# Attention over image positions: the maximum between the two additions of probabilities in each fourth unit

## The edit

In units with U % 4 = 0 VectorE ran both additions of unit U - 1 and then the maximum; now it runs the first addition, the maximum, then the second addition, the order of all other units. No operation is added, removed or resized.

```diff
                     if B.on(unit := U - 1, UNITS):
                         add_probs(B, unit, 0)
-                        if U % 4 == 0:
-                            add_probs(B, unit, 1)
                     if B.on(event := U + MAX0, UNITS):
                         head, it = divmod(event, IT)
                         if it % 4 == 0 and (v := at(64 * HEADS, 64 * head)) is not None:
                             dve.wait_ge(max_loaded[it // 4], v)
                         dve.wait_ge(s1_done, at(UNITS, event + 1))
                         maximum(it, s1[:])
-                    if U % 4 != 0 and B.on(unit := U - 1, UNITS):
+                    if B.on(unit := U - 1, UNITS):
                         add_probs(B, unit, 1)
```

## The program it belongs to

```python
B, C, H, W = x.shape                       # 16, 512, 32, 32
S = H * W; d_k = C // 8; scale = d_k ** -0.5
xr = x.reshape(B, C, S).transpose(0, 2, 1)
qkv = (xr @ w_qkv + b_qkv).reshape(B, S, 8, 3 * d_k)
q, k, v = jnp.split(qkv, 3, axis=-1)
attn = jnp.einsum('bihd,bjhd->bijh', q, k) * scale
attn = jax.nn.softmax(attn, axis=2)
out = jnp.einsum('bijh,bjhd->bihd', attn, v).reshape(B, S, C)
out = (out @ w_proj + b_proj).transpose(0, 2, 1).reshape(B, C, H, W) + x
```

## Baseline

| | |
|---|---|
| time, median of 3 runs | 516.31 us (lowest 515.18) |
| profiled execution | 514.0 us, span 511.9 us on its slowest core |
| spans of the 8 cores | 510.6 to 511.9 us |
| granted TensorE clock, all cores | 0.997 to 1.000 |
| PE (TensorE matmul) busy | 500.1 us, 98% |
| DVE (VectorE) busy | 425.3 us, 83% |
| POOL (GpSimd) busy | 377.0 us, 74% |
| ACT (ScalarE) busy | 372.9 us, 73% |
| share of the chain that ended last | PE 90%, DVE 3%, ACT 2%, DMA 2%, POOL 1% |

### One profiled run, no edit

One profiled execution on the slowest core, in us unless ns is written; L12 is line 12 of the kernel. 1 busy time (PEld: TensorE's weight loads), 2 busy tenths in 40 slices (PEclk: granted clock), 3 DMA queues, 4 the chain that ended last, 5 costly groups with the idle time before them and its releaser, 6 DMA issues.

```text
span 511.9 us, 7591 instructions; the slowest of 8 cores (510.6 to 511.9 us)
## 1 busy us (share of the span) xinstructions
PE 500.1 (98%) x2322; PEld 402.5 (79%) x2322; DVE 425.3 (83%) x547; ACT 372.9 (73%) x701; POOL 377.0 (74%) x294
## 2 busy tenths in 40 slices
PE   7999999999999998999999999999999999999997
PEld 5697868888888776788888888889888788777775
DVE  2568988989899898999789977888987888999764
ACT  3627887777787888877778667778777867788830
POOL 4738786778767899779677776687766887799850
PEclk9999999999999999999999999999999999999999
DMA  7965571505051363615155451525224161732114
GB/s 199 270 145 179 190 190 24 124 19 125 16 125 22 78 150 83 140 18 124 52 125 152 120 160 35 134 84 124 64 71 129 39 144 43 157 104 62 59 56 166
DMA packets 48502, 55.04 MB, mean 108 GB/s; under 512 B 28847, under 2 KB 30895, under 8 KB 48206
## 3 DMA queue, kind: packets, MB, share of 16 engines
q1 hardware_dynamic: 48462, 54.55, 41.6%
HBM read 20.91 MB, written 8.52 MB: 57 GB/s over the span
## 4 chain that ended last, share of the span: by engine, by line
PE 90%; DVE 3%; ACT 2%; DMA 2%; issue 1%; POOL 1%; SPq 1%; DVEq 0%; ACTq 0%
PE ps_g L503 20%; PE ps_o L550 11%; PE ps_o L552 11%; PE st_all L634 11%; PE st_all L632 11%; PE s L530 10%; PE ps_g L519 7%; DMA ring_all<-x_in 2%; PE st_all L503 2%; PE st_all L536 2%; PE st_all L537 1%; POOL p_hl L1101 1%; PE ps_o L519 1%; PE s L503 1%; PE acc L503 1%
## 5 line engine op out<-in xcount | busy, mean ns | idle before, releaser
L1101 POOL TENSOR_TENSOR p_hl<-p,p_hl 128x512 fp32r<-128x512 f32 x256 | 330.3, 1312 | 105.2 <-ACT p_hl L830 102.4
L827 ACT ACTIVATE p<-st_all 128x512 f32<-128x512 f32 x256 | 154.7, 604 | 84.0 <-PE st_all L634 62.9
L916 DVE TENSOR_REDUCE nm<-s 128x1 fp32r<-128x1024 f32 x125 | 152.1, 1217 | 39.2 <-PE s L530 36.7
L830 ACT ACTIVATE p_hl<-st_all 128x512 fp32r<-128x512 f32 x256 | 155.8, 608 | 0.0
L913 DVE TENSOR_TENSOR acc<-acc,p 128x512 f32<-128x512 f32 x192 | 132.7, 691 | 10.0 <-ACT p_hl L830 3.2
L550 PE MATMUL ps_o<-p_hl,v_hl 128*128 128x512 f32 x256 | 101.5, 396 | 1.6 <-POOL p_hl L1101 1.6
L632 PE MATMUL st_all<-q,k 128*128 128x512 f32 x256 | 100.1, 391 | 0.1
L552 PE MATMUL ps_o<-p_hl,v_hl 128*128 128x512 f32 x256 | 100.2, 391 | 0.0
L634 PE MATMUL st_all<-q,k 128*128 128x512 f32 x256 | 100.1, 391 | 0.0
L530 PE MATMUL s<-k,q 128*128 128x512 f32 x246 | 76.7, 393 | 1.7 <-DVE nm L916 1.7
L550 PEld LDWEIGHTS ps_o<-p_hl,v_hl 128*128 128x128 f32 x256 | 48.1, 188 | 19.9 <-POOL p_hl L1101 5.9
(11 more groups left out here) (155 smaller groups left out, 660.5 us busy)
## 6 DMA issues: line engine op xcount, KB each, us to landing
k<-qk_h SPq DMA_DIRECT2D x32, 256.0 KB, 4.1
ring_all<-x_in SPq DMA_DIRECT2D x16, 256.0 KB, 4.0
q<-qk_h SPq DMA_DIRECT2D x16, 256.0 KB, 3.8
q<-qk_l SPq DMA_DIRECT2D x16, 256.0 KB, 4.9
k<-qk_l SPq DMA_DIRECT2D x16, 256.0 KB, 5.0
q<-q SPq DMA_DIRECT2D x31, 128.0 KB, 4.9
rinv<-rinv_d SPq DMA_DIRECT2D x31, 128.0 KB, 2.9
wq_pair<-wq_d SPq DMA_DIRECT2D x6, 512.0 KB, 4.6
```

The costliest lines, as they stand in the source:

```text
L827: nc.scalar.activation(p[:, to, :], st[slot % RING][:], ACT.Exp, scale=SCALE)
L830: nc.scalar.activation(p_h[:, to, :], st[slot % RING][:], ACT.Exp, scale=SCALE).then_inc(st_free, 1)
L916: nc.vector.tensor_reduce(nm[:, it:it + 1], bank, AXX, ALU.max, negate=True).then_inc(max_done, 1)
L1101: nc.gpsimd.tensor_tensor(p_l[:, to, :], p[:, to, :], p_h[:, to, :].bitcast(f32), ALU.subtract).then_inc(pl_done, 1)
```

## Forecast, written ahead of the run

TensorE, busy 500.1 of 511.9 us, was taken to bound the kernel. With probably no gain from the earlier maximum and 2 us lost to the later copy, 516.3 + 2 gave about 518 us, predicted 518.0, range 515.0 to 523.5.

## On the chip

Run time went up by 1.4%.

The changed kernel takes 522.48 us (median of 8 runs, 521.09 to 523.22) against 515.18 us for the kernel before on the same chip: ratio 1.0136, 95% interval 1.0121 to 1.0152, or 7.0 us slower. Runs in a slower state, in which the cores of a die show a lower granted clock (565.42 us in one run here), are left out of every median and ratio. The time lies within the stated range, but the likeliest value, 518.0 us, allowed 2 us of loss where 7 came. The profiled execution took 521.09 us.

A forecast was written before the change was run, and what follows sets the result against it.

The forecast's parts named there:

- the stated range: Whole kernel: 515.0 to 523.5 us; chance 0.91 of a time within 2%, 0.08 of slower by over 2%.
- the likeliest value: Whole kernel: 516.3 us plus 2 us of loss, about 518 us.
- the resource and the mechanism: TensorE bounds the kernel, busy 500.1 of 511.9 us; no work is removed, only its waits get longer or shorter.
- the stall read for one place: Behind the copy at 206.96 us: a 1.22 us shift against 0.77 us of slack leaves TensorE a 0.45 us stall.
- nothing is gained by the earlier maximum: TensorE's waits for a maximum, 1.7 us in three places: gain at most that, probably nothing.
- the term of the sum for the late copy: ScalarE's copy of acc, up to 1.22 us later, delays exponentials and low parts: 2 us for all together.
- the 8 places: Copies where ScalarE already waits for the second addition, 6.2 us in all: full shift, 3.6 us as upper estimate.

## Afterwards

### Why the forecast loss was too small

**The cause.** The change puts VectorE's second addition, the last of a half (four units), behind the maximum. ScalarE's copy of the accumulator needs that addition, ScalarE works in order, and it has no gap between the copy and the next unit's exponentials. So the copy, VectorE's end of the half behind it, the exponentials and GpSimd's low parts all come late to TensorE, which was 98% busy and has little idle time to make up for it. With the copy alone made to wait for the maximum, and VectorE's order untouched, the kernel lost 2.0% (527.49 us against 517.22). With the new order and a constant copied in place of the accumulator, so that nothing waits for the addition, the loss was gone (516.63 us); the old order with that constant took 517.19 us.

**Right: the resource and the mechanism.** The forecast had TensorE's work unchanged and the time grow by its waiting, by way of the copy, the exponentials and the low parts. TensorE's busy time stayed (500.1 and 500.7 us), and the gaps between its matmuls grew from 11.6 to 17.8 us, most of all ahead of the weighted values, which take the low parts.

**Right by luck: the stall read for one place.** Behind ScalarE's copy at 206.96 us of the kernel before, a stall of 0.45 us of TensorE ahead of the next unit's weighted values was forecast, and 0.45 us stand there. But the copy came 1.41 us later and not 1.22, two subtractions of GpSimd took 3.00 us and not 2.53, and TensorE itself was 0.7 us later. Over this half and the one ahead of it TensorE lost nothing (30.8 us before, 30.5 after).

**Right: nothing is gained by the earlier maximum.** At most 1.7 us of TensorE's waits for a maximum were to be had, and probably none. With the link to the copy cut, the new order still shows 1.6 us of them in two places and no shorter time. The largest, 1.3 us, is for the maximum of the unit before the changed one, which the change does not move. That these waits nearly vanish in the changed kernel (0.3 us) is no gain: TensorE has lost the time earlier.

**Wrong: the term of the sum for the late copy.** It was 2 us for all halves together; 7.0 us were measured. The forecast took the 8 places where ScalarE already waited for the addition as the ones that would suffer (one of them is the copy behind the loop, which the change does not touch), and let the other halves absorb most of the shift, because ScalarE and GpSimd are busy 73% and 74%; 3.6 us as an upper estimate for the 8 places became 2 us for everything. Counted half by half, TensorE lost 2.7 us in the 7 halves with such a wait, and 4.1 us in the other 24. The step that failed is reading a slack from a busy share. In each of these 24, ScalarE came to the copy at most 0.92 us behind the end of the addition, less than the 1.22 us of the maximum now put ahead of it, so waiting was in sight in every one. In the changed kernel ScalarE waits at 30 of its 31 copies in the loop, 29.4 us in all, where it waited at 7 for 5.4 us. ScalarE does have idle time, but in the half at 119 us it lies two units further on, ahead of the exponentials (1.48 us before, none after), behind the point where TensorE needs the result. Much of the lateness was absorbed all the same: of 24 us more at the copies, 13.5 us were made up ahead of exponentials that wait for VectorE's first addition of a half (17.6 to 4.1 us), and 11 halves lost nothing at all. The busy share does not tell which halves these are.

**Wrong: a path left out.** The sum had only the exponentials. The copy also leads to VectorE's low part of the accumulator, acc_l, on which TensorE's column sums wait, and to the addition behind it that frees the bank of the weighted values. TensorE's named waits for acc_l rose by 2.9 us (0.3 to 3.2), those for GpSimd's low parts by 2.1 us (1.6 to 3.7). The two do not simply add: with the sums moved behind the weighted values the kernel was no faster (ratio 1.0164 against 1.0136, intervals overlapping), and TensorE waited 7.6 us for the addition that frees the bank; but ScalarE then waited 14.9 us for the later sums, so that run does not part the two cleanly. How the 7.0 us divide between the two paths stays open.

**Left out of the sum: longer subtractions.** GpSimd's subtractions took 1341 ns in the mean instead of 1312, because 28 of the 256 took 1.5 to 1.8 us where 12 did before, each of them beside a VectorE instruction with two inputs in SBUF. With the late copy removed and VectorE's order kept there were 9 (mean 1309 ns), so they come of the late copy and not of the order. They go together with the loss: of the 12 halves of the changed kernel without a long subtraction 11 lost nothing, and the 19 with one or more lost 6.0 of the 6.8 us. Whether the lateness would have cost TensorE as much without them, no run shows.

### What to carry to other kernels

When an operation is moved back on one engine, follow what waits for it on an engine that works in order, and read the slack there from the timeline, in ordinary stretches as well as tight ones: end of the producer to arrival of the consumer. A busy share of 73% did not tell that slack here, since part of the idle time lay behind the point where the result was needed. Ask also what the late work will then fall beside. In this kernel the operation that another engine's queue waits for goes ahead of the one whose result is wanted a unit later, and a wait that is moved to another place on the bounding engine is not a wait removed.

### What the runs showed of the hardware

VectorE has two kinds of addition here: of two tiles that both lie in SBUF, and of one SBUF tile to the accumulator in PSUM. In the changed kernel (times, ns min/median/max, first and last start in us):

```profile
L913 DVE TENSOR_TENSOR acc<-acc,p x192: 677/689/700, 44.7 to 496.7; 128x512 f32<-128x512 f32 x192
L910 DVE TENSOR_TENSOR acc<-p x32: 684/1096/1796, 43.2 to 489.3; 128x512 f32<-128x512 f32 x32
```

The first kind (L910) takes 0.68 to 1.80 us, the second (L913) 0.677 to 0.700 us in all its 192 executions. At 126 us of the changed kernel it was GpSimd that paid, with four subtractions in 5.64 us beside an addition of 1.22 us; at 121 us of the kernel before four had taken 5.03 us, and the addition beside them took 1.75 us. Which of the two pays follows who was there first. In the kernel before, 22 of the 32 two-tile additions began while one subtraction ran and saw no second one; 21 of them took what was left of that subtraction plus 0.55 to 0.56 us. The 27 subtractions of both kernels that began while such an addition ran took what was left of it plus 1.14 to 1.15 us, 1.53 to 1.82 us in all, where the short ones take at most 1.33.

The Trainium skill, page "SBUF — State Buffer", section "Who interferes with whom", says that a VectorE instruction with two SBUF inputs contends with a GpSimd instruction that reads SBUF, that one with at most one SBUF input does not (outside VectorE's two-port modes), and that issue order decides who blocks. The trace agrees with all three: 0.68 to 1.80 us for the one kind, 0.677 to 0.700 us for the other, and the engine that begins second waits for the first: VectorE for the rest of the subtraction, GpSimd for the rest of the addition.
